# Second low rank product in two row halves of one bank, with its bias moved to the residual

## Time and profile before

| what | value |
|---|---|
| time before, median of 3 runs | 583.28 us (581.33 to 584.77) |
| profiled execution, its own time | 584.2 us |
| its span on the slowest core (core 0) | 582.2 us |
| spans of all cores | 566.2 to 582.2 us |
| busy PE / PEld / DVE / ACT / POOL | 478.1 / 351.8 / 341.3 / 252.9 / 148.8 us |

### The profile page before, as it was taken

How to read it: one execution, slowest core, us unless ns; L and a number is a source line. 1 busy time by engine, 2 the same in 40 slices (tenths; PEclk the granted TensorE clock), 3 DMA queues, 4 the chain that set the end, 5 groups by cost and what they waited for, 6 DMA issues and landing times. The chain is left out here.

```text
span 582.2 us, 8531 instructions; the slowest of 8 cores (566.2 to 582.2 us)
## 1 busy us (share of the span) xinstructions
PE 478.1 (82%) x3330; PEld 351.8 (60%) x3330; DVE 341.3 (59%) x703; ACT 252.9 (43%) x407; POOL 148.8 (26%) x95
## 2 busy tenths in 40 slices
PE   6736866696939998798698999865999999999787
PEld 4312222243937776586687988754788888887532
DVE  0757675434558879464867343583385666666920
ACT  1443626882047876226233342212645555453042
POOL 3276580599021521001001010161101010200400
PEclk9955755588558999788898999988989999999969
DMA  4577100000051034803020000200343521300001
GB/s 123 166 204 188 67 1 1 0 2 2 1 180 21 5 78 74 218 6 75 12 67 1 2 2 1 100 1 11 144 142 98 168 86 50 59 0 1 1 0 36
DMA packets 28377, 34.84 MB, mean 60 GB/s; under 512 B 13559, under 2 KB 20642, under 8 KB 27826
## 3 DMA queue, kind: packets, MB, share of 16 engines
q1 hardware_dynamic: 27970, 33.72, 21.4%
q10 hardware_dynamic: 368, 0.59, 0.4%
HBM read 29.41 MB, written 4.46 MB: 58 GB/s over the span
## 5 line engine op out<-in xcount | busy, mean ns | idle before, releaser
L684 DVE TENSOR_REDUCE maxima<-scores 128x2 f32<-128x1024 f32 x32 | 39.1, 1223 | 29.5 <-PE scores L734 29.5
L625 ACT ACTIVATE probs<-scoresT 128x512 f32<-128x512 f32 x64 | 34.1, 597 | 29.3 <-PE scoresT L759 27.9
L734 PE MATMUL scores<-kstack,qstack 48*128 48x512 f32 x64 | 22.2, 677 | 27.4 <-DVE maxima L684 27.0
L1188 POOL TENSOR_TENSOR ro<-osum,minus_half 128x8 f32<-128x8 f32 x4 | 7.5, 1872 | 137.5 <-DVE osum L1639 137.5
L2245 ACT ACTIVATE up<-m_ups,b 128x512 f32<-128x512 f32 (+1 forms) x27 | 18.5, 685 | 46.7 <-PE m_ups L2445 46.7
L2352 DVE SCALAR_TENSOR_TENSOR pre<-m_ups,b,up 128x512 f32<-128x512 f32 (+1 forms) x27 | 20.1, 743 | 30.4 <-ACT up L2245 30.1
L734 PEld LDWEIGHTS scores<-kstack,qstack 48*128 48x128 f32 x64 | 9.0, 274 | 36.3 <-DVE maxima L684 34.6
L759 PE MATMUL scoresT<-qstack,kstack 49*128 49x512 f32 x64 | 22.1, 673 | 9.5 <-DMA qstack<-negmax 5.8
L769 PE MATMUL heads<-probs,vones 128*32 128x256 f32 x256 | 29.8, 537 | 0.0
L1224 ACT ACTIVATE qkvg<-g_front 128x512 f32<-128x512 f32 x32 | 18.5, 594 | 21.7 <-PE g_front L1781 14.2
L2439 PE MATMUL m_ups<-m_XT_hi,vg_hi 128*128 128x512 f32 (+1 forms) x60 | 25.4, 424 | 2.6 <-DVE pre L2352 1.8
(11 more groups left out here) (383 smaller groups left out, 1322.0 us busy)
## 6 DMA issues: line engine op xcount, KB each, us to landing
qkvg<-in_w SPq DMA_DIRECT2D x9, 704.0 KB, 4.1
late<-g_blocks SPq DMA_DIRECT2D x4, 1024.0 KB
w<-in_w2a SPq DMA_DIRECT2D x9, 256.0 KB
staged<-qk_hi SPq DMA_DIRECT2D x8, 256.0 KB, 5.2
staged<-qk_lo SPq DMA_DIRECT2D x4, 256.0 KB, 5.5
room<-in_Wk SPq DMA_DIRECT2D x1, 1024.0 KB, 9.7
room<-in_Wq SPq DMA_DIRECT2D x1, 1024.0 KB, 11.7
room<-in_Wv SPq DMA_DIRECT2D x1, 1024.0 KB, 7.2
```

The lines of the kernel that those rows point to most:

```text
L625: act.activation(probs[:, n % RING, i, :], scoresT[:, i, :], ACT.Exp, scale=0.25)\
L684: dve.tensor_reduce(maxima[:, t, 2 * p:2 * p + 2], scores[:, 0:2, :], AXX, ALU.max).then_inc(score_free, 1)
L734: mm = pe.matmul(scores[:, j, :], qstack[rows, p, t * P:(t + 1) * P], kstack[rows, p, :], start=True, stop=True)
```

```diff
-        self.v2 = sb("v2", [RANK + 1, D])
+        self.v2, self.b2 = sb("v2", [2 * RANK, D]), sb("b2", [P, D])
...
-        sp.dma_start(self.v2[:, :], w["V2"]).then_inc(self.loaded, 16)
+        for half in range(2):
+            sp.dma_start(self.v2[half * RANK:(half + 1) * RANK, :], w["V2"]).then_inc(self.loaded, 16)
+        sp.dma_start(self.b2[:, :], w["b2"].partition_broadcast(P)).then_inc(self.loaded, 16)
...
-        QT = sb("QT", [RANK + 1, S])
+        QT = sb("QT", [2 * RANK, S])
...
-            pool.memset(QT[RANK:RANK + 1, :], 1.0).then_inc(ones_done, 1)
-            pool.wait_ge(ones_done, 1)
             norm.pool_root(pool, 5)
...
-                act.activation(QT[0:RANK, :], rb[0:RANK, 1, :], ACT.Copy).then_inc(r_h[1].free, 1)
+                act.activation(QT[:, :], rb[:, 1, :], ACT.Copy).then_inc(r_h[1].free, 1)
...
+                weights.wait(dve)
+                dve.wait_ge(norm.x_done, 3 * NJ)
+                dve.tensor_tensor(resid[:, :, :], resid[:, :, :], weights.b2[:, :].unsqueeze(1).broadcast_to([P, NJ, D]),
+                                  ALU.add).then_inc(bias_added, 1)
+                dve.wait_ge(bias_added, 1)
                 dve.wait_ge(stored, t * 16 + 1)
...
-                for f in range(NFT):
-                    h_h[f % 2].wait_emptied(pe, t, f)
-                    if f + 2 < NFT:
-                        up(f + 2)
-                    mm = pe.matmul(rb[0:RANK, 1, :], u2[:, f, :], H[:, f, :], start=(f == 0), stop=(f == NFT - 1))
+                for f in range(0, NFT, 2):
+                    for k in range(2):
+                        h_h[k].wait_emptied(pe, t, f + k)
+                        if f + 2 < NFT:
+                            up(f + 2 + k)
+                    for k in range(2):
+                        mm = pe.matmul(rb[RANK * k:RANK * (k + 1), 1, :], u2[:, f + k, :], H[:, f + k, :],
+                                       start=(f == 0), stop=(f == NFT - 2), skip_group_check=True)
                 mm.then_inc(r_h[1].full, 1)
                 r_h[1].wait_emptied(pe, t)
-                pe.wait_ge(ones_done, 1)
```

More of the change, by code:

```diff
@@ L2656, in wait @@
     def wait(self, eng):
-        eng.wait_ge(self.loaded, 5 * 16)
+        eng.wait_ge(self.loaded, 7 * 16)
         eng.wait_ge(self.v1_cut, 2)
@@ L2693, in low_rank_stage @@
         y_h = [Handoff(ctx, nc, f"f_yb{k}") for k in range(2)]
-        ones_done = sem("f_ones_done")
+        bias_added = sem("f_bias_added")
         block = ctx.enter_context(nc.Block())
@@ L2870, in layout @@
     w["fb1"] = c(i["L1_ffn_b1"].reshape(FF // P, P).T)
-    w["V2"] = c(np.concatenate([i["L1_ffn_V2"], i["L1_ffn_b2"][None]]))
+    w["V2"], w["b2"] = c(i["L1_ffn_V2"]), c(i["L1_ffn_b2"][None])
     return w
```

## The result

| | before | after |
|---|---|---|
| time, median (lowest to highest) | 583.24 us (581.33 to 584.77) | 579.78 us (577.64 to 580.51) |
| ratio after / before, 95% interval | | 0.9945 (0.9918 to 0.9971) |
| time of the profiled execution | 584.2 us | 579.91 us |
| its span on the slowest core | 582.2 us (core 0) | 578.1 us (core 7) |

The account below looks back on a forecast made before the run. TensorE was taken to set the pace up to the end of the U2 products: 3.7 us saved there, 0.2 us given back, bias addition free, so 583.3 - 3.5 = 579.8 us, range 577.6 to 582.2.

Parts of the forecast that it names:

- TensorE bounds the stage and the chain behind it shifts as a whole: From 563 us to the end of the U2 products TensorE hardly idles; its savings come off the end.
- a packed pair costs about what one product costs: U2 products: a pair about 1.0 us, the first 1.9; 4.9 us in all against 8.6, 3.7 us less.
- the up products keep their time: Last stage: up products keep number and width; with two ahead of each pair the gelus are done in time.
- The 0.2 us given back for unevenness of pairs: U2 pairs: 0.2 us of the 3.7 us saving was given back because pairs are uneven.
- the bias addition is free: One added VectorE addition of 128x1024, about 1.2 us, fits in 16.8 us idle; extra loads land some 50 us early.
- The way to slower: fp32 halves do not overlap and the lower clock doubles the V2 products' 2.0 us: about 585.3 us; slower: 0.04.

Follow-up runs that it names:

- second comparison: The changed kernel as it is, timed again beside the two kernels issuing each pair four times: 578.81 us against 582.55 us before, ratio 0.993 (0.9899 to 0.996).

## Why the prediction was right

**The main cause.** Two fp32 products of 64 columns each, put into rows 0 to 63 and 64 to 127 of the bank and issued one right behind the other, run at the same time on TensorE, which sets the pace of the last stage. The eight U2 products took 8.65 us on the path before and 4.97 after. With the same pair order but both products in one half they took 8.40 us; with two halves but an up product between them 1.00 us each, as before. With each pair issued four times the kernel took 588.99 us in two halves, 1.1% more than the kernel before, and 602.59 us in one half, 3.4% more, and no execution of the one came within 10 us of the other. Products in one half share their columns and also add into the same rows of the bank; no run parts these two, but the V2 products, which add to nothing, take no less time per column streamed (0.50 us for 256) than a U2 product in one half (0.86 us for 512), so the adding is an unlikely cause. The whole change took the time from 583.24 to 579.78 us, and in a second comparison from 582.55 to 578.81 us.

**That TensorE bounds the stage and the chain behind it shifts as a whole**: right. After, TensorE is busy for 5.09 of the 5.10 us up to the end of the U2 products, and the V2 products begin 4.17 us earlier with their 2.01 us unchanged.

**That a packed pair costs about what one product costs**: right, about 1.0 us was forecast, and 1.9 for the first at the lower clock; measured 1.01 and 1.89, and 4.97 us in all against a forecast of 4.9. The estimate was taken from another stage of the same trace, where four products of 32 columns in four row groups of a bank took 1.01 us at half clock. Repeated many times, a pair costs 0.865 us in two halves and 1.72 in one, a factor of 2.0. By the Trainium skill, TensorEngine Tiling (Array Packing), section Theoretical Speedup, a small dimension of at most 64 gives "Up to 2×"; the repeated pairs reach it.

**That the up products keep their time**: this step missed, in the direction of more gain. Their number and width are the same, but from the first gelu on they took 1.87 + 1.11 + 1.13 = 4.11 us where they had taken 4.60 us, since an up of 0.66 us that stands alone between U2 products makes two of 1.13 us together. A pair in one half and its two ups take 1.86 + 1.13 = 2.99 us, two single products with their ups 2 x 1.66 = 3.32 us: 0.33 us for each return from one shape to the other that the pair order saves. It saves three (six ups stood alone, now three pairs stand together), 1.0 us by this price. With the pair order but both products in one half the stretch from the first up to the copy of Q was 13.93 us on the median of the cores, 1.0 us less than the 14.92 with only the bias moved. By the Trainium skill, TensorEngine Tiling (Array Packing), section Key Properties, a change of tiling mode drains the engine; the 0.33 us agree with that if going from 128 to 64 columns is such a change, although these runs don't show which part of it is a drain.

**The 0.2 us given back for unevenness of pairs**: the three pairs at full clock cost 1.01, and 2.07 for the last two, so hardly 0.1 us of the sum was lost. The last pair cost 1.06 us where a pair queued behind another cost 0.865 in the repeated run, and its weight load waited for the gelu of the last tile; that this wait is the reason is not shown. With 3.7 us for the products and 0.5 for the ups the traces give 4.2 us, not the 3.5 forecast. The measured 3.46 us do not contradict the 4.2, as the interval of the ratio reaches from 1.7 to 4.8 us, and the second comparison gave 3.74 us. That the forecast and the measured time differ by hundredths is chance; the mechanism and its size are not.

**That the bias addition is free**: right. It took 1.23 us, starting right behind the operation that makes the rest of P, and VectorE then waited 11.4 us for the V2 products. The added loads were issued by 501 us, 60 us before this addition. With the bias moved alone the kernel took 581.56 against 582.8 us, ratio 0.9989 (0.9966 to 1.0011).

**The way to slower** had two conditions, and neither came: the halves overlap, and the V2 products ran at full clock (granted clock 1.00 from 567 us on). The 3 us at the lower level that the stage has before are there after as well, and halve what is done in them; they now fall on two ups and a pair.

## What to carry to other kernels

When a product fills 64 of TensorE's 128 output columns and TensorE sets the pace, give two of them separate row halves of a bank and put them next to each other in the order: here the halves alone brought 0.9 us of the stretch and the order alone 1.0 us, and both together 4.2 us (14.92 - 10.68, medians of the cores), since the overlap needs both. The sum over the two halves can be left to a following product by stacking its weights twice, if that product has contraction rows to spare (64 of 128 used): the V2 products took 2.0 us with 64 rows, with 65 and with 128. A trace can hold the price already: the first stage of this kernel, which packs products, read with its granted clock, gave the U2 products to within 0.1 us.

## What the runs showed of the hardware

The overlap is complete for fp32, which takes two instructions for each product: sixteen products in eight pairs took 7.04 us in two halves, and eight products in four pairs took 7.01 us in one half.

Which clock a core has in the last stage differs within one execution, and is worth 1.4 us of the stretch. On core 5 of after the granted clock was 1.00 from the first up product to the end of the V2 products, and its chain has the first pair at full speed:

```profile
552.60 1.01 PE f_r L2791 x4
...
554.73 1.01 PE f_r L2791 x4
...
556.87 2.08 PE f_r L2791 x8
```

Its stretch is 9.26 us, against 10.70 on core 7. On core 2 of before the granted clock was 1.00 too, and the first U2 product took 1.00 us:

```profile
554.97 1.00 PE f_r L2784 x2
```

Its stretch is 13.38 us, against 14.88 on core 0. Between the two cores at full clock the gain is 4.12 us, hardly less than the 4.17 us between the slowest cores, which both spent about 3 us at half clock. Whether the change alters how many cores keep full clock is not shown: it was one of 8 before, and one and then four of 8 in the two profiles of after.
